# Shorter pauses between GpSimd's gathers in a two-layer graph attention: 192 columns in place of 320

### Which function is being tuned?

```python
q, k, v = x @ Wq.T, x @ Wk.T, x @ Wv.T
scores = where(adj.T, q @ k.T, -1e30)
attn = where(adj.T, softmax(scores, axis=1), 0)
x = layernorm(x + attn @ v)          # twice, with each layer's weights
```

### What does the change do?

One constant is changed, so that all 86 short pauses, 38 in layer 0 and 48 in layer 1, clear 192 columns in place of 320. The six long ones, the gathers, their order and all waits stay.

```diff
 LONG = 512
-SHORT = 320
+SHORT = 192
```

### What did one profiled run look like?

One profiled execution on the slowest core, in us unless ns is written; L12 is line 12 of the kernel. 1 busy time (PEld: TensorE's weight loads), 2 busy tenths in 40 slices (PEclk: granted clock), 3 DMA queues, 4 the chain that ended last, 5 costly groups with the idle time before them and its releaser, 6 DMA issues. The chain is left out here.

```text
span 200.1 us, 3716 instructions
## 1 busy us (share of the span) xinstructions
PE 158.3 (79%) x1068; PEld 134.3 (67%) x1068; DVE 123.5 (62%) x586; ACT 98.2 (49%) x285; POOL 144.3 (72%) x223
## 2 busy tenths in 40 slices
PE   2698999799999798396756887998687789877940
PEld 0586988689998687296644566897566578756730
DVE  1359688476777685868843032673838474857842
ACT  2003615676366672835772123762619274645870
POOL 5089698999899899899000899988899989998000
PEclk9999978999999999759978559999999957996998
DMA  6999993311334353435213133332234353434213
GB/s 181 297 322 301 345 310 92 84 47 52 85 103 112 100 148 92 132 94 141 79 56 105 52 90 88 88 79 79 80 97 143 79 138 93 141 84 132 74 52 113
DMA packets 20998, 24.91 MB, mean 124 GB/s; under 512 B 2032, under 2 KB 17904, under 8 KB 20976
## 3 DMA queue, kind: packets, MB, share of 16 engines
q0 software_dynamic: 4608, 12.59, 23.3%
q1 hardware_dynamic: 16368, 12.06, 20.3%
HBM read 20.45 MB, written 4.19 MB: 123 GB/s over the span
## 5 line engine op out<-in xcount | busy, mean ns | idle before, releaser
L792 DVE CUSTOM_DVE_ANT_0 prod<-Q,xd,d_none 128x256 f32<-128x256 f32 x64 | 30.2, 489 | 17.2 <-DMA xd<-x_rows,d_row 12.6
L352 POOL DMA_INDIRECT xd<-in_x,d_row x32 | 31.9, 995 | 12.1 <-DVE d_row L668 7.0
L1051 PE MATMUL PS<-M,xt 128*128 128x256 f32 x128 | 36.0, 430 | 3.7 <-ACT xt L444 3.7
L1167 PE MATMUL PS<-WvT,y_sb 128*128 128x256 f32 x128 | 36.0, 405 | 1.9 <-ACT y_sb L518 1.9
L347 POOL MEMSET pause<- 128x320 bf16 (+1 forms) x92 | 36.0, 392 | 0.1
L352 POOL DMA_INDIRECT xd<-x_rows,d_row x32 | 32.2, 1006 | 5.3 <-issue 5.3
L1051 PEld LDWEIGHTS PS<-M,xt 128*128 128x128 f32 x128 | 25.9, 213 | 8.0 <-ACT xt L444 4.6
L357 POOL DMA_INDIRECT xo<-x_rows,e_row x16 | 16.1, 1005 | 17.5 <-DMA x_rows<-X 15.0
L1167 PEld LDWEIGHTS PS<-WvT,y_sb 128*128 128x128 f32 x128 | 22.6, 196 | 5.8 <-ACT y_sb L518 2.8
L1155 PE MATMUL PS<-ident,both_rows 128*128 128x128 f32 x64 | 19.7, 308 | 8.5 <-DVE both_rows L833 6.2
L1157 PE MATMUL PS<-weight,xo 128*128 128x128 f32 x128 | 25.9, 304 | 0.0
(11 more groups left out here) (120 smaller groups left out, 282.5 us busy)
## 6 DMA issues: line engine op xcount, KB each, us to landing
adj_words<-in_adj SPq DMA_DIRECT2D x4, 1024.0 KB, 9.8
x_rows<-X SPq DMA_DIRECT2D x7, 256.0 KB, 2.1
out<-X SPq DMA_DIRECT2D x7, 256.0 KB
X<-in_x SPq DMA_DIRECT2D x2, 512.0 KB, 9.1
X<-in_x SPq DMA_DIRECT2D x1, 1024.0 KB, 10.1
W<-in_L_gnn_Wq SPq DMA_DIRECT2D x2, 256.0 KB, 6.6
W<-in_L_gnn_Wk SPq DMA_DIRECT2D x2, 256.0 KB, 6.8
xd<-in_x,d_row POOLq DMA_INDIRECT x32, 3.1
```

Source lines behind the costliest of these rows:

```text
L352: pool.indirect_dma_start(xd[:, t, k, :], None, rows, bass.IndirectOffsetOnAxis(ap=d_row[:, t, k:k + 1], axis=0)).then_inc(d_in[t][k], 16)
L792: dve.tensor_tensor_reduce(out=prod[:, S * j + k, :], in0=Q[:, t, :], in1=xd[:, t, k, :], op0=ALU.mult, op1=ALU.add, scale=-1.0, scalar=d_ ...
L1051: last = nc.tensor.matmul(PS[:, 7, j * D:j * D + D], xt[:, z % 2, j, h, :], M[:, z // PAIRS, h, :], start=(h == 0), stop=(h == H - 1))
L1167: last = nc.tensor.matmul(projected_into(j), y_sb[:, n % 2, j, h, :], WvT[:, layer, h, :], start=(h == 0), stop=(h == H - 1))
```

### How fast was the old version?

| | |
|---|---|
| three runs, us | 205.75, 204.85, 200.79 (median 204.85) |
| the profiled execution, us | 201.88 |
| its span, first to last instruction, us | 200.1 |
| busy: PE, PEld, DVE, ACT, POOL, us | 158.3, 134.3, 123.5, 98.2, 144.3 |
| mean granted clock of TensorE | 0.91 |

### Faster or slower?

Run time went down by 3.9%.

The changed kernel takes 193.69 us (median of four runs, 192.49 to 195.21) against 203.34 us for the kernel before (four runs, 200.79 to 205.75): ratio 0.961, interval 0.9514 to 0.9707, faster by 7.9 us (6.0 to 9.9). Forecast were 197.0 us, in a range of 193 to 204.5, and a gain of 6.4 us. The profiled execution takes 192.49 us and its span 190.7, against 201.88 and 200.1, so 9.4 us of span are to be found in the two traces.

The account below looks back on a forecast made before the run. The prediction took POOL's gather-and-pause step to bound layer 1, and layer 0 until PE becomes late. Gains of 2.0 us (layer 0) and 4.4 us (layer 1) sum to 6.4, from 203.3 to 197 us; range 193 to 204.5.

Parts of the forecast that it names:

- What bounds the kernel: Layer 1 runs at POOL's gather-and-pause pace up to 177.33 us; in layer 0's first pairs PE sets the pace.
- all of PE's idle but one waits for top scores: PE's rows with idle before them all wait for DVE's top scores (L1142), but for one.
- The price of a pause: On POOL, 192 columns take 275 ns against 381, counted as 0.107 us less each; gap and gather unchanged.
- Layer 0, 2.0 us: Layer 0's gather could come 2.7 us earlier, but PE can take only its idle of 0.23 + 1.79 us.
- smaller things, at nothing: Uncounted effects: pauses off the path, pauses holding up DVE, and TensorE's clock, about 1 us each in layer 0 and tail.
- Layer 1, 4.4 us: 41 short pauses before layer 1's 42nd gather, 0.107 us each; the whole 4.4 us arrives.
- The tail, unchanged: From 177.33 us to the end, the chain through PE, ACT and DVE holds no gather and keeps 22.8 us.
- The sum: Whole kernel: 2.0 + 4.4 = 6.4 us gained from a mean of 203.3, giving 197.
- PE taking POOL's place: Rival, both layers: PE at the lower clock holds the pairs; gain 3 us, time 200.3; chance 0.14.
- A floor under the step at 1.5 us: Rival: POOL's step has a floor of about 1.5 us that the pause only fills; time 203.3; chance 0.14.
- Slower by collisions with DVE: Rival: closer gathers run more often beside DVE operations; loses past a 1.113 us mean; time 209.4; chance 0.20.
- What the next profile was to show: Pauses 256 to 275 ns, steps 1.38 to 1.41 us, gathers at 0.96, layer 1's 47 steps about 68 us, less PE idle.

Follow-up runs that it names:

- e8: Kernel before with only layer 1's short pauses cut to 192 columns, layer 0's left at 320, e2 in more rounds: 196.91 us, ratio 0.9761.
- e2: Kernel before with only layer 1's short pauses cut to 192 columns, layer 0's left at 320: 198.37 us by its median, no ratio.
- e10: Kernel before without short pauses, the six long ones kept, e4 repeated in more rounds: 189.08 us, ratio 0.9386.
- e1: Kernel before with only layer 0's short pauses cut to 192 columns, layer 1's left at 320: 197.62 us, ratio 0.9819.
- e6: Kernel before, pauses still 320 columns, with 14 unused matmuls added on PE at each of several idle places: 201.65 us, ratio 0.9998.
- e9: Kernel before, pauses still 320 columns, with 7 unused matmuls added on PE at each of several idle places: 203.25 us, no ratio.
- e4: Kernel before with all short pauses left out, the six long ones kept: 187.98 us, ratio 0.9346.
- e3: Kernel before with all short pauses cut from 320 to 64 columns: 189.06 us, ratio 0.9386.
- e5: Kernel before with all short pauses lengthened from 320 to 448 columns: 209.63 us, ratio 1.045.
- e11: Kernel before without any pauses, the six long ones left out too, on one chip with e10: 189.82 us, ratio 0.9365.

### Why was the prediction right, step by step?

**What bounds the kernel.** Right in both layers. POOL's step is the pace of layer 1 (e8, and D and E at the other widths, show it), and PE stops the gain of layer 0 at the place named. One reading was too wide: that all of PE's idle but one waits for top scores holds for the rows picked, not for the trace, whose PE also waits for DVE's `both_rows`:

```profile
PE PS L1155 <- DVE both_rows L833: 6.2, 5, 1.6
```

The one of 1.56 us ends stretch B, and the change left it as it was (1.58).

**The price of a pause.** Taken as 275 ns, measured 275; the gap and the gather gave nothing back. The steps are 1.40 us, and the 47 steps of layer 1 took 66.7 us (173.64 - 106.96) where some 68 were forecast and 72.9 had been.

**Layer 0, 2.0 us.** The mechanism was right and the term too small, for two reasons. Its own stretch, A, gave 2.81 us; against the three profiles with 320 columns it is 1.8 to 2.8, 2.3 in the mean (43.63 - 41.33), so the 2.0 of PE's two idle times was a fair figure. That PE is late beyond that is shown by the floor: 128 or 192 columns less make A no shorter. What was left out is B: the clock there was put under "smaller things, at nothing", with about 1 us for the range. It gave 2.02 us in the profiled pair. It isn't dependable, as said above: against the mean of B over before, e2 and e8 (8.29), the seven profiles with short pauses have a mean of 7.49, 0.8 us less. What B wins can also be lost in C (18.52 us in e10). A, B and C together have a mean of 69.3 us in before, e2 and e8 and of 66.4 in the seven, 2.9 us less. By the runs, layer 0 alone was worth 3.6 us (interval 2.0 to 5.3).

**Layer 1, 4.4 us.** Right, and a little small. D fell by 5.46 us in the profiled pair; the means are 63.19 (before, e1, e6, e9) and 58.25 (after, e2, e8), 4.9 us. The 41 pauses are 41 x 0.106 = 4.3 of it, and the rest is what the gathers became shorter by: a mean of 1006 ns before and 987 in e1, and 981 to 984 in the profiles with 192 columns in layer 1; 41 x 0.025 = 1.0 us in the profiled pair, 0.1 to 0.2 against e1. With 320 columns it was also 1011 ns in e6 and 988 in e9, so how much of it belongs to the change is not settled.

**The tail, unchanged.** From the 42nd gather on 25.94 and 25.54 us: right.

**The sum.** 6.4 us lies inside the interval of 6.0 to 9.9, near its lower end, and the median of 193.69 us only 0.7 above the lower end of the range. In the profiled pair the gain is 9.4, 3.0 more: 2.0 of it B, whose clock was counted at nothing, 0.8 A, 1.1 D and 0.4 E, less 1.3 that setup and C gave back. The terms that were mis-sized most are thus TensorE's clock in B, taken as nothing, and layer 0; by the means over the profiles the clock's part of B is no more than 0.8.

**The rivals.** PE taking POOL's place is what happens in layer 0, but only after the gain that was counted; in layer 1 it did not come, not even with no pause (D and E together are 78.2 us in e4 and e10, against 79.0 in e3), though there PE is near: its waits for top scores in layer 1 are down to 3.8 to 4.0 us. A floor under the step at 1.5 us is refuted by 1.40, 1.29 and 1.26, and e5 shows that the other direction isn't capped either. Slower by collisions with DVE: it was to decide from a mean gather of 1.113 us, and the mean fell to 0.98; with 64 columns it is 0.99, with no pause at all 0.97. Long gathers are still there (1.07 us at 163.66 on POOL, with DVE's products of 163.80 and 164.15 beside it), but the mean says that they are no more frequent. The Trainium skill's warning in "SBUF — State Buffer", section "SBUF: two separate sides", is that DVE operations in a two-port mode keep GpSimd from writing descriptors. Whether these products run in such a mode no run here shows; a cost of coming closer isn't borne out by these means.

**What the next profile was to show.** All came but one. DVE's waits in layer 1 after the change, which answer to the earlier trace rows:

```profile
DVE prod L792 <- DMA xd<-x_rows,d_row: 12.8, 16, 1.4
...
DVE prod L781 <- DMA xo<-x_rows,e_row: 1.8, 3, 0.9
```

The wait for `xd` was to fall by 4 us and did not; the one for `xo` fell by 3.8, and the two together from 18.2 to 14.6. The sum was the thing to forecast, since which of a pair's gathers is awaited depends on where in its order DVE catches up.

**A version that beats both.** No short pauses: 187.98 and 189.08 us, ratios 0.9346 and 0.9386. The pauses were of use in no run of this study.

### What carries over to other kernels?

An instruction whose result nobody reads, on an engine that others wait for, costs its full time up to the point where another engine becomes the limit; find that point by the first row of the other engine with no idle before it, stage by stage, and count the instructions ahead of it. Before trimming such filler in steps, try the kernel without it: here 192 columns took about six tenths of what was to be had (a ratio of 0.961 where 0.935 was possible, intervals in the sections above). And where a wait goes ahead of a stretch that ran at a lowered TensorE clock, name the clock as a term with both its prices, not as a remark: it was worth 2 us in one profile and nothing in another.

### What did the runs show of the hardware that was not expected?

- The idle before an indirect gather on GpSimd is 0.16 to 0.17 us behind a memset and 0.30 behind another gather. A pause of 0.17 us between two gathers is therefore all but free (steps of 1.29 and 1.26 us).
- Most gathers of 128 rows of 1 KB take 0.95 to 0.96 us on GpSimd (some up to 1.2), whether the next one follows after 0.30 us or after 0.65 (e4 and e5).
- GpSimd's memset of a 128-row bf16 tile: 168 ns for 64 columns, 275 for 192, 381 for 320, 489 for 448, 539 to 558 for 512.
- A DVE conversion of 128x8 that takes 0.17 us by itself took 0.27 to 0.53 in seven profiles in which it began inside a gather, and ended with the gather to 0.02 us; begun inside a memset it ended with the memset (before). But three small DVE operations begun 0.10 to 0.38 us into a gather of e11 took their 0.16 to 0.17 us.
- With PE's instructions the same and in the same order, the 32 or 33 matmul records of stretch B ran at a granted clock of 1.00 in three profiles with short pauses in layer 0 and of about 0.8 in four, 5.07 and 6.5 to 6.6 us of work, behind the same wait of 2.2 us.
